# Moving a mixture-of-experts tail from six groups of 111 tokens to five of 128 through ten small SBUF-to-SBUF copies

## The chip, the cores and the metric

One Trainium2 chip, one core. The metric is device time in microseconds; a launch of this kernel is one execution of the program below.

## The reference, cut to what matters

Sixteen images become 16 x 37 = 592 tokens of 256 numbers. Attention inside each image, a residual and a layer norm give h1; eight experts of inner width 1024 follow, of which each token uses two; a residual and a second layer norm give the output.

```python
h = tokens(x)                                       # (16, 37, 256)
h = layernorm(h + attention(h))                     # h1
logits = h @ gate                                   # 8 experts
weights, selected = top_k(logits, 2); weights = softmax(weights)
g, u = h @ w1[e], h @ w3[e]                         # for every expert e
eo = (silu(g) * u) @ w2[e]
out = layernorm(h + sum over the two chosen e of weights[e] * eo)
```

## The kernel before

Everything is one program with instruction streams written out by hand for five engines; semaphores order them, and no planner moves anything.

**Groups.** Up to the experts the tokens lie in NG = 6 groups of GT = 111 tokens (three whole images; the last group has 37), a token a partition. `h1_x` (L182) holds h1 and two index columns for each token; `choice_w` (L218, the weights of the two choices) and `last_w` (L223, what the last two experts in turn owe a token) are small tiles in the same layout.

**Experts.** The experts are taken in eight turns, most loaded first, with room for WIDTH = 208, 208, 176, 168, 160, 156, 144, 128 tokens (L37). GpSimd has scattered every h1 row twice into `x_rows` in DRAM, sorted by expert. For turn p, SyncE loads `w1` and `w3` (L430, L431, 1 MiB each), then the rows of the expert (`load_x`, L455, a 2 x HALF_W[p] row copy onto HALF_W[p] partitions), then `w2` (L434, 1 MiB). These loads for turn p + 2 are issued in turn p (L463 to L473): `w1` and `w3` when the gate and up products of turn p are done (`s_gu_mm`), the rows after that, `w2` when the down products of turn p are done (`s_y_mm`). SyncE is one in-order queue. TensorE does, per turn, `gates(p)` (L782, 64 matmuls), the transposes of the next turn's rows (`next_rows(p + 1)`, L765, which waits for those rows at L857), and the down products (L871). After it `y_rows` (L773) transposes the turn's result, ScalarE copies it to `y_sb`, and GpSimd scatters it to DRAM (L563), turns 0 to 5 to `home_rows`, turn 6 to `late_rows`.

**The last turn** stays on chip. `select_last` (L1265) compares the token's place in the last expert (`place_last`, made in turn 0 by `in_turn`) with 1 to 128 and so makes the 0/1 matrix `sel`, group by group, at the end of turn 3. TensorE transposes `sel` after the gates of turn 7 (L882, bf16), ScalarE copies that to `selT` (L1050); the down products of turn 7 (L890) give `y_last`, and `placed` (L919) multiplies `selT` by `y_last`, which puts each row at its token.

**The tail** runs over the six groups. SyncE reads `y_tok` (both home rows of each token, L478) once the scatters of turns 0 to 5 have landed, and `late_tok` (L485) once that of turn 6 has. VectorE makes `sum_first` (L1374) and `sum_second` (L1381), twelve in all, three ahead of turn 7 and eight between its `hid` products (L1406); then `late_sum` (L1395), six; then, for each group, the last sum out of PSUM (L1461), statistics (L1186), aggregate (L1191), reciprocal (L1196); ScalarE takes the root (L967) and normalises groups 0 to 3 (L973), with a shift made by GpSimd (L534), VectorE normalises the last two (L1223). Each group of 111 rows is stored in two parts, 96 and 15 rows (32 and 5 for the last, `parts`, L387); SyncE issues eight of the twelve stores (L507) and ScalarE four (L1080). `choice_weights` (L1346) runs at the end of turn 4 and raises `s_last_w`.

Between turn 7 and the tail each engine reads one number and branches (`further_passes`, L368) over a part that handles an overfull expert; it isn't entered.

The last part of SyncE's loop, into which the change puts its copies:

```python
for p in range(E):
    par = p % 2
    if p + 2 < E:
        e = expert_at(p + 2)
        sp.wait_ge(s_gu_mm, MT * p + MT)
        load_w13(e, par)
        if p > 0:
            sp.wait_ge(s_y_dram[(p - 1) % 2], 16 * ST * ((p + 1) // 2))
        load_x(p + 2, e)
        sp.wait_ge(s_y_mm, p + 1)
        load_w2(e, par)
```

Of the kernel before, what the change touches and what calls it, by code (L numbers as in the profile page):

```python
# [20 lines left out]
TOK = B * T  # L21
D = 256
# [23 lines left out]
TANH_IN = 3  # L46
HOME_COL, LATE_COL, XW = D, D + 1, D + 2
REGION = 640
# [3 lines left out]
SUMS_AHEAD = 3  # L52
# [6 lines left out]
BY_SYNC = 2  # L59
# [22 lines left out]
V_W = V_POS + DT * T  # L82

# [30 lines left out]
def vit_layer(nc, patches, tok_w, vecs, attn_w, bf, gate, w1, w3, w2, consts, out):  # L114
# [8 lines left out]
    with ExitStack() as ctx:  # L123
# [19 lines left out]
        iota = cst[0:GT, C_IOTA:C_IOTA + SLOTS]  # L143
        spare = cst[:, C_SLOT:C_SLOT + 2]
# [37 lines left out]
        h1_x = sb("h1_x", [GROUP_P[0], NG, XW])  # L182
# [30 lines left out]
        place_last = sb("place_last", [GT, NG])  # L213
# [4 lines left out]
        choice_w = sb("choice_w", [GT, 2, NG])  # L218
# [4 lines left out]
        last_w = sb("last_w", [GT, 2, NG])  # L223
# [16 lines left out]
        y_tok = patch_sb[0:GROUP_P[0]].rearrange("p h k t -> p (h k t)")[:, 0:NG * 2 * D].rearrange("p (g k d) -> p g k d", g=NG, k=2)  # L240
        late_tok = sb("late_tok", [GROUP_P[0], NG, D])
        mix = sb("mix", [GT, NG, D])
        mix2 = v_sb
        mix3 = resid
        out_sb = pre
# [79 lines left out]
        s_y_tok = [sem(f"s_y_tok{g}") for g in range(NG)]  # L325
        s_late_tok = [sem(f"s_late_tok{g}") for g in range(NG)]
# [59 lines left out]

        def parts(g):  # L387

            whole = GROUP[g] // 16 * 16
            return (0, whole), (whole, GROUP[g])  # L390
# [23 lines left out]
        def _(sp):  # L414
# [68 lines left out]
            for g in range(NG):  # L483
                n = GROUP_P[g]
                sp.dma_start(late_tok[0:n, g], y_late[DUMP + g * GT:DUMP + g * GT + n, :]).then_inc(s_late_tok[g], 16)  # L485

            sp.wait_ge(s_most, 1)
            with further_passes(sp):
                with sp.Fori(0, E) as e:
                    for c in range(PASSES):  # L490
                        n = e * PASSES + c
                        if c == 0:
                            all_stored(sp)
                        sp.dma_start(w13_sb[:, 0, 0, :], w1[bass.ds(e, 1)].rearrange("o p c -> (o p) c")).then_inc(o_w, 16)
                        sp.dma_start(w13_sb[:, 0, 1, :], w3[bass.ds(e, 1)].rearrange("o p c -> (o p) c")).then_inc(o_w, 16)
                        sp.dma_start(w2_sb[:, 0], w2[bass.ds(e, 1)].rearrange("o p m d -> (o p) m d")).then_inc(o_w, 16)
                        sp.dma_start(xg[:, 0], x_parts[bass.ds(e, 1), c * SLOTS:(c + 1) * SLOTS, :].rearrange("o (t p) c -> p (o t) c", p=SLOT_T)).then_inc(o_w, 16)
# [3 lines left out]
                sp.wait_ge(s_mix, NG)  # L501
                token_rows(lambda g: o_y_tok)

            for g in range(NG):
                finished(sp, g, s_out, s_out_late)
# [7 lines left out]
        def _(pool):  # L513
# [63 lines left out]
            with further_passes(pool):  # L577
                for g in range(NG):
                    pool.wait_ge(s_y_tok[g], 16)
# [11 lines left out]
            shifts(range(BY_VECTOR[0]), s_rstd2, s_shift2)  # L591
# [3 lines left out]
        def _(pe):  # L595
# [284 lines left out]
            for g in range(NG):  # L880
                n = GROUP[g]
                last = pe.transpose(bank[0:w, 7, :].bitcast(BF16)[:, g * 128:g * 128 + n], sel[0:n, g, :], ident_b[0:n, 0:n])  # L882
# [34 lines left out]
            def placed(g, m, both):  # L917

                last = pe.matmul(bank[0:GROUP[g], g % 4, m * 128:(m + 1) * 128], selT[:, g, 0:GROUP[g]], y_last[:, m * 128:(m + 1) * 128], start=True, stop=True)  # L919
                if both:  # L920
                    last.then_inc(s_last_mm, 1)
# [6 lines left out]
            for g in range(NG):  # L928
                n = GROUP[g]
# [8 lines left out]
        def _(act):  # L938
# [110 lines left out]
            for g0, g1, n in ((0, NG - 1, GT), (NG - 1, NG, GROUP[NG - 1])):  # L1049
                last = act.activation(selT[:, g0:g1, 0:n],  # L1050
                                      bank[0:WIDTH[LAST], 7, :].bitcast(BF16)[:, g0 * 128:g1 * 128].rearrange("p (g c) -> p g c", c=128)[:, :, 0:n],
                                      ACT.Copy)
            last.then_inc(s_selT, 1)
# [18 lines left out]
            for g in range(NG + 1):  # L1072
                if g < NG:
                    root(g, s_mv2, s_std2)
                if g >= 1 and g - 1 not in BY_VECTOR:
                    normalise(g - 1, mix2, out_sb, s_shift2, s_out)
# [7 lines left out]
        def _(dve):  # L1084
# [17 lines left out]
            def tables():  # L1102
# [4 lines left out]
                dve.tensor_copy(ident_b[:], cst[0:GT, C_ID:C_ID + GT]).then_inc(s_const, 1)  # L1107
# [157 lines left out]
            def select_last():  # L1265

                w = WIDTH[LAST]
                for g in range(NG):
                    last = dve.tensor_scalar(sel[:, g, :], iota[:, 0:w], place_last[:, g:g + 1], None, ALU.is_equal)
                last.then_inc(s_sel, 1)  # L1270
# [99 lines left out]
            def sum_first(g, arrived, count, partly):  # L1370

                n = GROUP[g]
                dve.wait_ge(arrived[g], count)
                dve.scalar_tensor_tensor(out=mix2[0:n, g, :], in0=y_tok[0:n, g, 0, :], scalar=choice_w[0:n, 0, g:g + 1],  # L1374
                                         in1=h1[0:n, g, :], op0=ALU.mult, op1=ALU.add).then_inc(partly, 1)

            def sum_second(g, partly, done):

                n = GROUP[g]
                dve.wait_ge(partly, g + 1)  # L1380
                dve.scalar_tensor_tensor(out=mix[0:n, g, :], in0=y_tok[0:n, g, 1, :], scalar=choice_w[0:n, 1, g:g + 1],  # L1381
# [9 lines left out]
            def late_sum(g):  # L1391

                n = GROUP[g]
                dve.wait_ge(s_late_tok[g], 16)
                dve.scalar_tensor_tensor(out=mix3[0:n, g, :], in0=late_tok[0:n, g, :], scalar=last_w[0:n, 0, g:g + 1],  # L1395
                                         in1=mix[0:n, g, :], op0=ALU.mult, op1=ALU.add).then_inc(s_mix3, 1)

            for p in range(E):
# [29 lines left out]
            for k in range(SUMS_AHEAD + MT, 2 * NG):  # L1428
                early_sum(k)

            with further_passes(dve):
# [14 lines left out]
                dve.wait_ge(o_y_tok, 16 * NG)  # L1446
                dve.memset(last_w[:], 0.0).then_inc(o_slot, 1)
                dve.wait_ge(o_slot, 1)
                for g in range(NG):
                    sum_first(g, (o_y_tok,) * NG, 16 * NG, o_partly)  # L1450
                    sum_second(g, o_partly, o_mix)
                dve.wait_ge(o_mix, NG)

            dve.wait_ge(s_mix, NG)
            for g in range(NG):
                late_sum(g)
            for g in range(NG):
                n = GROUP[g]
                dve.wait_ge(s_last_mm, g + 1)
                dve.wait_ge(s_mix3, g + 1)  # L1460
                dve.scalar_tensor_tensor(out=mix2[0:n, g, :], in0=bank[0:n, g % 4, 0:D], scalar=last_w[0:n, 1, g:g + 1],  # L1461
                                         in1=mix3[0:n, g, :], op0=ALU.mult, op1=ALU.add).then_inc(s_mix2, 1)
                if g >= 1:
                    aggregate(g - 1, s_mv2)
                if g >= 2:
                    one_over_std(g - 2, s_std2, s_rstd2)
                residual(g, mix2, s_mix2)
            one_over_std(NG - 2, s_std2, s_rstd2)
            aggregate(NG - 1, s_mv2)
# [47 lines left out]
```

## Time and profile before

| | us |
|---|---|
| median of 3 runs | 186.57 |
| lowest, highest | 185.43, 187.21 |
| the profiled execution, whole | 187.26 |
| its span, first to last instruction | 185.4 |

The span is what the trace covers; 1.9 us lie around it. The profile's views give each instruction's start and duration, the engine's idle time before it and what ended that, the share of time in which the 16 DMA engines moved packets, and the chain of work that ended last. "SPq" is SyncE issuing a DMA; "PEld" is TensorE's weight load.

### The profile page before, as it was taken

The page shows a single profiled execution, that of the slowest core. Times are in us where ns is not written, and L with a number is a line of the kernel's source. Part 1 is how long each engine was busy: PE and PEld are TensorE (multiplying, and loading weights), DVE is VectorE, ACT ScalarE, POOL GpSimd, SP SyncE. Part 2 cuts the span into 40 slices and gives each one's busy share as a digit, 9 for nine tenths or more (in the row PEclk, how much of TensorE's full clock was granted, in tenths as well). Part 3 has the DMA queues.
Part 4 walks back from the last instruction along what each step waited for, and adds up shares of the span by engine and source line. Part 5 has one row for each costly group of instructions (what it writes and reads, how often), then busy time and mean ns, then how long its engine had stood idle before and what let it go on. Part 6 is the DMA issues. An engine that isn't in the chain of part 4 may idle for free.

```text
span 185.4 us, 3063 instructions
## 1 busy us (share of the span) xinstructions
PE 174.7 (94%) x1119; PEld 159.1 (86%) x1121; DVE 74.0 (40%) x282; ACT 49.3 (27%) x142; POOL 38.7 (21%) x57
## 2 busy tenths in 40 slices
PE   7799999999999999899999999999999999999950
PEld 3577788848687999799999999999999999999930
DVE  0041785589554223222312502412402302347794
ACT  3000013958201220132033113213213114133273
POOL 6000372015047750040004004003003004003010
PEclk9999999999589999999999999999999999999996
DMA  6999999981004992992794297298198298451404
GB/s 141 323 412 337 381 384 374 384 345 66 0 25 106 417 403 57 340 357 106 256 363 148 58 415 265 42 394 318 38 398 310 50 413 287 121 164 50 125 16 115
DMA packets 14354, 43.16 MB, mean 233 GB/s; under 512 B 1967, under 2 KB 6386, under 8 KB 11138
## 3 DMA queue, kind: packets, MB, share of 16 engines
q1 hardware_dynamic: 13022, 40.40, 60.9%
q0 software_dynamic: 1216, 2.51, 4.1%
q8 instruction: 9, 0.15, 0.3%
q10 hardware_dynamic: 100, 0.05, 0.1%
q14 instruction: 7, 0.06, 0.1%
HBM read 32.59 MB, written 10.36 MB: 232 GB/s over the span
## 4 chain that ended last, share of the span: by engine, by line
PE 86%; DVE 6%; DMA 2%; issue 2%; SPq 1%; ACT 0%; DVEq 0%; POOLq 0%; POOL 0%; ACTq 0%
PE bank L782 40%; PE bank L871 18%; PE bank L613 5%; PE bank L624 4%; PE bank L644 3%; DMA patch_sb<-patches 2%; PE bank L599 2%; PE bank L757 2%; PE bank L702 2%; PE bank L773 2%; PE bank L765 1%; PE bank L654 1%; DVE resid L1395 1%; PE bank L723 1%; DVE v_sb L1461 1%
## 5 line engine op out<-in xcount | busy, mean ns | idle before, releaser
L782 PE MATMUL bank<-xT,w_sb 128*128 128x208 f32 (+6 forms) x512 | 76.0, 307 | 0.9 <-DVE xT L1297 0.8
L782 PEld LDWEIGHTS bank<-xT,w_sb 128*128 128x128 f32 x512 | 73.8, 190 | 1.4 <-DVE xT L1297 0.9
L1406 DVE TENSOR_TENSOR hid<-gated,bank 128x208 f32<-128x208 f32 (+6 forms) x64 | 21.1, 330 | 74.4 <-ACT gated L1038 74.4
L871 PE MATMUL bank<-hid,w_sb 128*128 128x208 f32 (+5 forms) x224 | 34.6, 312 | 0.0
L1038 ACT ACTIVATE gated<-bank 128x208 f32<-128x208 f32 (+6 forms) x64 | 19.9, 311 | 52.4 <-PE bank L782 52.4
L871 PEld LDWEIGHTS bank<-hid,w_sb 128*128 128x128 f32 x224 | 33.2, 190 | 0.1
L563 POOL DMA_INDIRECT home_rows<-y_sb,home_idx x12 | 11.6, 966 | 77.3 <-ACT y_sb L1029 75.5
L613 PE MATMUL bank<-patch_sb,tok_w_sb 128*128 128x288 f32 x48 | 12.7, 423 | 1.2 <-DMA patch_sb<-patches 1.2
L613 PEld LDWEIGHTS bank<-patch_sb,tok_w_sb 128*128 128x128 f32 x48 | 9.5, 201 | 4.6 <-DMA patch_sb<-patches 2.1
L1019 ACT ACTIVATE yT<-bank 128x416 f32<-128x416 f32 (+5 forms) x7 | 3.2, 461 | 33.1 <-PE bank L871 33.1
L599 PE MATMUL bank<-warm_b 128*128 128x512 bf16 x21 | 8.8, 523 | 1.4 <-DVE warm_b L1093 1.2
L624 PE MATMUL bank<-hT,attn_w_sb 128*128 128x296 f32 x32 | 8.1, 412 | 0.0
L1134 DVE SCALAR_TENSOR_TENSOR rope_t<-bank,vec,cst 128x296 f32<-128x296 f32 x16 | 7.3, 520 | 1.6 <-PE bank L624 1.6
L551 POOL DMA_INDIRECT x_rows<-h_x,row_idx x6 | 5.8, 967 | 9.6 <-DVE row_idx L1291 8.1
L624 PEld LDWEIGHTS bank<-hT,attn_w_sb 128*128 128x128 f32 x32 | 6.1, 190 | 1.9
L985 ACT ACTIVATE vf_w<-bank 128x512 f32<-128x512 f32 x1 | 0.6, 597 | 25.1 <-PE bank L636 25.1
L525 POOL TENSOR_TENSOR qk<-rope_t 128x296 f32<-128x296 f32 x4 | 3.3, 813 | 19.1 <-DVE rope_t L1134 19.1
L534 POOL TENSOR_SCALAR shift<-mv,rstd 111x1 f32<-111x1 f32 x8 | 2.1, 267 | 24.4 <-DVE rstd L1196 24.4
L757 PEld LDWEIGHTS bank<-rope_t,h_x 111*128 111x128 f32 (+1 forms) x24 | 5.6, 246 | 1.1 <-DVE rope_t L1263 0.7
L757 PE MATMUL bank<-rope_t,h_x 111*128 111x208 f32 (+1 forms) x24 | 6.3, 421 | 0.0
L551 POOL DMA_INDIRECT x_rows<-patch_sb,row_idx x6 | 5.6, 936 | 1.8 <-issue 1.8
L644 PE MATMUL bank<-vf_w,hT 128*111 128x256 f32 (+1 forms) x24 | 5.9, 380 | 0.0
(142 smaller groups left out, 163.0 us busy)
## 6 DMA issues: line engine op xcount, KB each, us to landing
w_sb<-w SPq DMA_DIRECT2D x24, 1024.0 KB, 6.9
x_rows<-blank SPq DMA_DIRECT2D x1, 5160.0 KB, 28.5
patch_sb<-patches SPq DMA_DIRECT2D x5, 288.0 KB, 5.2
home_rows<-y_sb SPq DMA_DIRECT2D x4, 320.0 KB, 7.6
patch_sb<-home_rows SPq DMA_DIRECT2D x5, 224.0 KB, 4.0
attn_w_sb<-attn_w SPq DMA_DIRECT2D x1, 1024.0 KB, 8.1
late_rows<-y_sb SPq DMA_DIRECT2D x2, 320.0 KB, 10.5
late_tok<-late_rows SPq DMA_DIRECT2D x5, 112.0 KB, 2.1
```

Source lines behind the costliest of these rows:

```text
L551: pool.indirect_dma_start(x_dram[:, :], bass.IndirectOffsetOnAxis(row_idx[0:n, k, g:g + 1], 0), rows[0:n, g, :], None).then_inc(s_x_rows, 16)
L563: pool.indirect_dma_start(rows[:, :], bass.IndirectOffsetOnAxis(home_idx[0:h, p, t, :], 0), y_sb[0:h, par, t, :], None).then_inc(s_y_dram[ ...
L599: pe.matmul(bank[:, banks[k % len(banks)], :], warm_b[:, 0:128], warm_b[:], start=True, stop=True)
L613: last = pe.matmul(bank[:, 2 * half + m, 0:HALF_P], tok_w_sb[:, k, m * 128:(m + 1) * 128], patch_sb[:, half, k, :], start=(k == 0), stop=( ...
L624: last = pe.matmul(bank[:, 4 * (1 - half) + 2 * w + eo, 0:HALF_T], attn_w_sb[:, w, k, eo * 128:(eo + 1) * 128], hT[:, k, half * HALF_T:(ha ...
L644: last = pe.matmul(bank[0:n, VALUE_BANK[g // 2], (g % 2) * D:(g % 2 + 1) * D], hT[:, k, cols(g)], vf_w[:, k, :], start=(k == 0), stop=(k = ...
L757: last = pe.matmul(bank[:, 5 + m, 0:SLOTS], h1[0:n, g, m * 128:(m + 1) * 128], sel0[0:n, g, :], start=(g == 0), stop=(g == NG - 1))
L782: last = pe.matmul(bank[:, m % 4, which * SLOTS:which * SLOTS + width], w13_sb[:, par, which, c0:c0 + 128], x[:, k, 0:width], start=(k == ...
L871: last = pe.matmul(bank[:, 4, m * w:(m + 1) * w], w2_sb[:, par, t, m * 128:(m + 1) * 128], hid[:, t, 0:w], start=(t == 0), stop=(t == MT - 1))
L1038: act.activation(gated[:, m % 2, 0:w], bank[:, m % 4, 0:w], ACT.Silu).then_inc(s_silu, 1)
L1134: last = dve.scalar_tensor_tensor(out=per_image(rope_t[:, n % 2, j, :], T), in0=per_image(bank[:, b0 + eo, 0:HALF_T], T), scalar=vec[:, (V ...
L1406: dve.tensor_tensor(hid[:, m, 0:w], gated[:, m % 2, 0:w], bank[:, m % 4, SLOTS:SLOTS + w], ALU.mult).then_inc(s_hid, 1)
```

## The change

The tail's group becomes 128 tokens: TG = 5, TAIL = 128, 128, 128, 128, 80. So h1, the two weights, the two last weights and the place are put side by side in one row of 261 floats (`h1_row`, 1,044 bytes), and SyncE copies these rows from the six groups into `tok_row` (which lies in the space of `qk`) by ten DMAs, of 111, 17, 94, 34, 77, 51, 60, 68, 43 and 37 rows, in turn 4 behind `load_w2`. `select_last` moves from the end of turn 3 to the end of turn 6 and waits for these copies. All tiles and loops of the tail run over five groups; the tail's buffers are their own now. Two early sums instead of three stand ahead of turn 7. Each group is stored by one DMA, all by SyncE.

```diff
+SHARES_TURN = 4
+PIECES = 10
+SHARE_COL, LAST_SHARE_COL, LAST_PLACE_COL, ROW_W = XW, XW + 2, XW + 4, XW + 5
+TG = -(-TOK // 128)
+TAIL = [min(128, TOK - g * 128) for g in range(TG)]
-SUMS_AHEAD = 3
+SUMS_AHEAD = 2
+def pieces():
+    for g in range(NG):
+        t = g * GT
+        while t < g * GT + GROUP[g]:
+            end = min((t // 128 + 1) * 128, g * GT + GROUP[g])
+            yield g, t - g * GT, t // 128, t % 128, end - t
+            t = end
...
-        h1_x = sb("h1_x", [GROUP_P[0], NG, XW])
+        h1_row = sb("h1_row", [GROUP_P[0], NG, ROW_W])
+        h1_x = h1_row[:, :, 0:XW]
-        choice_w = sb("choice_w", [GT, 2, NG])
+        choice_w = h1_row[0:GT, :, SHARE_COL:SHARE_COL + 2].rearrange("p g k -> p k g")
+        tok_row = qk[:].rearrange("p a b t -> p (a b t)")[:, 0:TG * ROW_W].rearrange("p (g c) -> p g c", c=ROW_W)
-        sel = sb("sel", [GT, NG, WIDTH[LAST]], BF16)
-        selT = sb("selT", [WIDTH[LAST], NG, GT])
+        sel = sb("sel", [128, TG, WIDTH[LAST]], BF16)
+        selT = sb("selT", [WIDTH[LAST], TOK])
...
                     load_w2(e, par)
+                if p == SHARES_TURN:
+                    sp.wait_ge(s_last_w, 1)
+                    for g, p0, tg, q0, n in pieces():
+                        sp.dma_start(tok_row[q0:q0 + n, tg, :], h1_row[p0:p0 + n, g, :]).then_inc(s_tok_row, 16)
             def token_rows(done):
-                for g in range(NG):
-                    n = GROUP_P[g]
-                    sp.dma_start(y_tok[0:n, g], homes[g * GT:g * GT + n]).then_inc(done(g), 16)
+                for g, n in enumerate(TAIL):
+                    sp.dma_start(y_tok[0:n, g], homes[g * 128:g * 128 + n]).then_inc(done(g), 16)
...
-                for p0, p1 in parts(g)[0:2 if g < BY_SYNC else 1]:
-                    sp.dma_start(out_rows[g * GT + p0:g * GT + p1, :], out_sb[p0:p1, g, :]).then_inc(s_out_dram, 16)
-            sp.wait_ge(s_out_dram, 16 * 2 * NG)
+                sp.dma_start(out_rows[g * 128:g * 128 + n, :], out_sb[0:n, g, :]).then_inc(s_out_dram, 16)
+            sp.wait_ge(s_out_dram, 16 * TG)
...
             def select_last():
-                w = WIDTH[LAST]
-                for g in range(NG):
-                    last = dve.tensor_scalar(sel[:, g, :], iota[:, 0:w], place_last[:, g:g + 1], None, ALU.is_equal)
+                dve.wait_ge(s_tok_row, 16 * PIECES)
+                for g, n in enumerate(TAIL):
+                    last = dve.tensor_scalar(sel[0:n, g, :], iota_last[0:n, :], tok_row[0:n, g, LAST_PLACE_COL:LAST_PLACE_COL + 1], None, ALU.is_equal)
                 last.then_inc(s_sel, 1)
...
-                if p == 3:
+                if p == SHARES_TURN:
+                    choice_weights()
+                if p == LATE:
                     select_last()
-                if p == 4:
-                    choice_weights()
...
-            for g in range(BY_SYNC, NG):
-                finished(act, g, s_out, s_out_late)
-                p0, p1 = parts(g)[1]
-                act.dma_start(out_rows[g * GT + p0:g * GT + p1, :], out_sb[p0:p1, g, :]).then_inc(s_out_dram, 16)
```

## Rows read from the trace of the kernel before

**Rows 1.** The page: span, busy time by engine.
```profile
span 185.4 us, 3063 instructions
PE 174.7 (94%) x1119; PEld 159.1 (86%) x1121; DVE 74.0 (40%) x282; ACT 49.3 (27%) x142; POOL 38.7 (21%) x57
```

**Rows 2.** The chain that ended last, 153 us on: start, us, what.
```profile
153.35 5.88 PE bank L782 x48
159.23 0.39 PE bank L765 x4
159.62 4.12 PE bank L871 x32
```

**Rows 3.** Issues of SyncE, 120 us on, in order of time.
```profile
137.52 0.34 SPq L434 DMA_DIRECT2D w_sb<-w  x1
...
146.58 0.33 SPq L430 DMA_DIRECT2D w_sb<-w  x1
...
147.57 0.75 SPq L455 DMA_DIRECT2D xg<-x_rows  x1
```

**Rows 4.** Tail, all engines, in order of time.
```profile
173.95 2.46 DVE L1395 SCALAR_TENSOR_TENSOR resid<-late_tok,last_w,mix 111x256 f32<-111x256 f32 x6 [1.10 <-issue]
...
175.49 0.28 ACT L1056 ACTIVATE y_last<-bank 128x128 f32<-128x128 f32 x1 [1.51 <-PE bank L890]
...
176.33 0.48 DVE L1461 SCALAR_TENSOR_TENSOR v_sb<-bank,last_w,resid 111x256 f32<-111x256 f32 x1
...
180.57 0.46 DVE L1461 SCALAR_TENSOR_TENSOR v_sb<-bank,last_w,resid 37x256 f32<-37x256 f32 x1
...
182.57 0.41 DVE L1223 TENSOR_SCALAR pre<-v_sb,mv,rstd 37x256 f32<-37x256 f32 x1
```

**Rows 5.** Last store of ScalarE's queue.
```profile
183.39 0.31 ACTq L1080 DMA_DIRECT2D out<-pre  x1
```

**Rows 6.** Bf16 transposes of sel, by line: durations, first and last start.
```profile
L882 PEld LDWEIGHTS bank<-ident_b,sel x6: 93/98/100, 171.0 to 171.5; 111*128 111x128 bf16 x5, 37*128 37x128 bf16 x1
```

**Rows 7.** DMA issues of the page: KB each, us to landing.
```profile
w_sb<-w SPq DMA_DIRECT2D x24, 1024.0 KB, 6.9
...
late_tok<-late_rows SPq DMA_DIRECT2D x5, 112.0 KB, 2.1
```

**Rows 8.** DMA packets of the ring q1 in 147:158.4, 132.5:145 and 119:131.
```profile
q1 hardware_dynamic: 576, 3.28, 79.0%
...
xg<-x_rows SPq DMA_DIRECT2D x1, 129.0 KB, 7.4
...
q1 hardware_dynamic: 588, 3.29, 70.1%
...
q1 hardware_dynamic: 601, 3.31, 72.7%
```

**Rows 9.** Stretches: us, busy by engine (count), TensorE clock, DMA share, GB/s.
```profile
143.00:144.00 1.00, 1.00 (x10) 1.00 (x9) 0.32 (x1) 0.30 (x1) 0.60 (x1) 1.00 0.38 129
...
150.00:152.00 2.00, 2.00 (x18) 2.00 (x17) 0.00 (x0) 0.47 (x2) 0.00 (x0) 1.00 0.99 418
...
162.00:162.50 0.50, 0.50 (x7) 0.50 (x6) 0.47 (x2) 0.00 (x0) 0.00 (x0) 1.00 1.09 367
...
182.50:183.00 0.50, 0.00 (x0) 0.00 (x0) 0.44 (x2) 0.00 (x0) 0.00 (x0) 0.52 0.50 144
```

**Rows 10.** SyncE's issues around the blanking of x_rows.
```profile
13.17 0.41 SPq L439 DMA_DIRECT2D x_rows<-blank  x1
13.62 20.05 SPq L444 DMA_DIRECT2D home_rows<-y_sb  x4
```

**Rows 11.** VectorE at turn 3's end and between turns 6 and 7.
```profile
L1269 DVE TENSOR_SCALAR sel<-cst,place_last x6: 275/276/277, 119.9 to 120.9; 111x128 bf16<-111x128 f32 x6
...
161.74 0.48 DVE L1374 SCALAR_TENSOR_TENSOR v_sb<-patch_sb,choice_w,h_x 111x256 f32<-111x256 f32 x1 [1.52 <-DMA patch_sb<-home_rows]
...
164.97 0.29 DVE L1406 TENSOR_TENSOR hid<-gated,bank 128x128 f32<-128x128 f32 x1 [1.57 <-ACT gated L1038]
```

More of the change, by code:

```diff
@@ L58 @@
 BY_VECTOR = (NG - 2, NG - 1)
-BY_SYNC = 2
+TAIL_BY_VECTOR = (TG - 2, TG - 1)
 WARM = 6
@@ L324, in vit_layer @@
         s_selT = sem("s_selT")
-        s_y_tok = [sem(f"s_y_tok{g}") for g in range(NG)]
-        s_late_tok = [sem(f"s_late_tok{g}") for g in range(NG)]
+        s_tok_row = sem("s_tok_row")
+        s_y_tok = [sem(f"s_y_tok{g}") for g in range(TG)]
+        s_late_tok = [sem(f"s_late_tok{g}") for g in range(TG)]
         s_last_w = sem("s_last_w")
@@ L577, in _ @@
             with further_passes(pool):
-                for g in range(NG):
+                for g in range(TG):
                     pool.wait_ge(s_y_tok[g], 16)
@@ L589, in _ @@
                     pool.sem_inc(o_scatters, 1)
-            shifts(range(BY_VECTOR[0]), s_rstd2, s_shift2)
+            for g in range(TAIL_BY_VECTOR[0]):
+                n = TAIL[g]
+                pool.wait_ge(s_rstd2, g + 1)
+                pool.tensor_scalar(shift2[0:n, g:g + 1], mv2[0:n, g, 0:1], rstd2[0:n, g:g + 1], -1.0,
+                                   ALU.mult, ALU.mult).then_inc(s_shift2, 1)
         @block.tensor
@@ L879, in _ @@
             pe.wait_ge(s_sel, 1)
-            for g in range(NG):
-                n = GROUP[g]
+            for g, n in enumerate(TAIL):
                 last = pe.transpose(bank[0:w, 7, :].bitcast(BF16)[:, g * 128:g * 128 + n], sel[0:n, g, :], ident_b[0:n, 0:n])
@@ L917, in placed @@
             def placed(g, m, both):
-                last = pe.matmul(bank[0:GROUP[g], g % 4, m * 128:(m + 1) * 128], selT[:, g, 0:GROUP[g]], y_last[:, m * 128:(m + 1) * 128], start=True, stop=True)
+                last = pe.matmul(bank[0:TAIL[g], g % 4, m * 128:(m + 1) * 128], selT[:, g * 128:g * 128 + TAIL[g]], y_last[:, m * 128:(m + 1) * 128], start=True, stop=True)
                 if both:
@@ L927, in _ @@
                     placed(g, m, m == DT - 1)
-            for g in range(NG):
-                n = GROUP[g]
+            for g, n in enumerate(TAIL):
                 if g >= 4:
@@ L1048, in _ @@
             act.wait_ge(s_selT_mm, 1)
[L1049 to L1053, printed above, removed]
+            act.activation(selT[:], bank[0:WIDTH[LAST], 7, :].bitcast(BF16)[:, 0:TOK], ACT.Copy).then_inc(s_selT, 1)
             for m in range(DT):
@@ L1070, in _, with tail_root, tail_normalise @@
                     act.wait_ge(o_y_dram, 16 * ST * (n + 1))
[L1072 to L1076, printed above, removed]
-            for g in range(BY_SYNC, NG):
-                finished(act, g, s_out, s_out_late)
-                p0, p1 = parts(g)[1]
-                act.dma_start(out_rows[g * GT + p0:g * GT + p1, :], out_sb[p0:p1, g, :]).then_inc(s_out_dram, 16)
+            def tail_root(g):
+                n = TAIL[g]
+                act.wait_ge(s_mv2, g + 1)
+                act.activation(std2[0:n, g:g + 1], mv2[0:n, g, 1:2], ACT.Sqrt, bias=eps_col[0:n, :]).then_inc(s_std2, 1)
+            def tail_normalise(g):
+                n = TAIL[g]
+                act.wait_ge(s_shift2, g + 1)
+                act.activation(out_sb[0:n, g, :], mix2[0:n, g, :], ACT.Identity, scale=rstd2[0:n, g:g + 1],
+                               bias=shift2[0:n, g:g + 1]).then_inc(s_out, 1)
+            tail_root(0)
+            for g in range(TG):
+                if g + 1 < TG:
+                    tail_root(g + 1)
+                if g not in TAIL_BY_VECTOR:
+                    tail_normalise(g)
         @block.vector
@@ L1391, in late_sum @@
             def late_sum(g):
-                n = GROUP[g]
+                n = TAIL[g]
                 dve.wait_ge(s_late_tok[g], 16)
-                dve.scalar_tensor_tensor(out=mix3[0:n, g, :], in0=late_tok[0:n, g, :], scalar=last_w[0:n, 0, g:g + 1],
+                dve.scalar_tensor_tensor(out=mix3[0:n, g, :], in0=late_tok[0:n, g, :], scalar=tok_row[0:n, g, LAST_SHARE_COL:LAST_SHARE_COL + 1],
                                          in1=mix[0:n, g, :], op0=ALU.mult, op1=ALU.add).then_inc(s_mix3, 1)
@@ L1422, in _ @@
                     choices()
-                if p == 3:
+                if p == SHARES_TURN:
+                    choice_weights()
+                if p == LATE:
                     select_last()
-                if p == 4:
-                    choice_weights()
-            for k in range(SUMS_AHEAD + MT, 2 * NG):
+            for k in range(SUMS_AHEAD + MT, 2 * TG):
                 early_sum(k)
@@ L1444, in _ @@
                         dve.wait_ge(o_y_dram, 16 * ST * (n + 1))
-                dve.wait_ge(o_y_tok, 16 * NG)
-                dve.memset(last_w[:], 0.0).then_inc(o_slot, 1)
+                dve.wait_ge(o_y_tok, 16 * TG)
+                dve.memset(tok_row[:, :, LAST_SHARE_COL:LAST_SHARE_COL + 2], 0.0).then_inc(o_slot, 1)
                 dve.wait_ge(o_slot, 1)
-                for g in range(NG):
-                    sum_first(g, (o_y_tok,) * NG, 16 * NG, o_partly)
+                for g in range(TG):
+                    sum_first(g, (o_y_tok,) * TG, 16 * TG, o_partly)
@@ L1451, in _, with tail_statistics @@
                     sum_second(g, o_partly, o_mix)
-                dve.wait_ge(o_mix, NG)
-            dve.wait_ge(s_mix, NG)
-            for g in range(NG):
+                dve.wait_ge(o_mix, TG)
+            dve.wait_ge(s_mix, TG)
+            for g in range(TG):
                 late_sum(g)
-            for g in range(NG):
-                n = GROUP[g]
+            def tail_statistics(g):
+                n = TAIL[g]
+                dve.wait_ge(s_mix2, g + 1)
+                dve.bn_stats(stats2[0:n, g, :], mix2[0:n, g, :]).then_inc(s_link, 1)
+                linked[0] += 1
@@ L1459, in _ @@
+            for g, n in enumerate(TAIL):
                 dve.wait_ge(s_last_mm, g + 1)
                 dve.wait_ge(s_mix3, g + 1)
-                dve.scalar_tensor_tensor(out=mix2[0:n, g, :], in0=bank[0:n, g % 4, 0:D], scalar=last_w[0:n, 1, g:g + 1],
+                dve.scalar_tensor_tensor(out=mix2[0:n, g, :], in0=bank[0:n, g % 4, 0:D], scalar=tok_row[0:n, g, LAST_SHARE_COL + 1:LAST_SHARE_COL + 2],
                                          in1=mix3[0:n, g, :], op0=ALU.mult, op1=ALU.add).then_inc(s_mix2, 1)
```

84 lines of the change are left out of this document (51 added, 33 removed).

## The prediction

> **What bounds the kernel now.** I read the page first: TensorE is busy in 94% of a span of 185.4 us [rows 1]. Then the chain of waits: it is TensorE's gates, transposes and down products, each starting where the one before ends; at 159.23 us the transposes of the last turn's rows follow the gates of turn 6 directly, and the down products follow them [rows 2]. Whatever delays one of these moves the end one for one. Then the tail in order of time: the last products give way at 175.5 us to ScalarE's copy, then VectorE carries the path from 176.33 us, group after group, to 182.98 us (182.57 + 0.41) [rows 4], and the span ends 2.4 us later with the landing of the stores. The last of these is ScalarE's 5-row store, issued at 183.39 us [rows 5], because its queue runs behind. So there are two places where time can be won or lost: the tail, and TensorE's unbroken chain.
>
> **The tail, part by part.** (a) The transposes of `sel` are five, not six; a weight load of one is 0.10 us [rows 6], and they stand on TensorE's path: -0.1. (b) Late sums: 2.46 us for six, 0.41 each [rows 4]. One fewer, and one early sum fewer behind the last `hid` product, free VectorE by 0.8 to 0.9 us earlier. But its first sum out of PSUM then waits for the product placed with `y_last`, whose copy ends at 175.77 (175.49 + 0.28) [rows 4]: two fp32 products follow, so about 176.2 less the 0.1 of (a). Of 0.9 us I count 0.2, (a) included. (c) In the last loop six groups start between 176.33 and 180.57 us: 0.85 us each, whether the group has 111 or 37 tokens (0.48 and 0.46 us) [rows 4]. So one group fewer is worth 0.85, and 128 partitions instead of 111 cost nothing. (d) Twelve stores become five. VectorE's last result would be there at 182.98 - 0.2 - 0.85 = 181.93 us, and the one store of 80 rows follows at once, against 183.39 - 182.98 = 0.4 us behind it now. The late rows of 112 rows land 2.1 us after issue [rows 7], so the end is 181.95 + 2.1 + 0.3 (SyncE's last instructions) = 184.3: the tail gives 1.1 us, between 0.9 (landing as slow as 2.4) and 1.5 (the whole 0.4 besides the 1.05). The reads of home rows and late rows are five instead of six, of 128 rows; VectorE has 1.5 us of idle time before the first and 1.6 us before its first product of turn 7 [rows 11], so nothing there is on the path.
>
> **select_last moved.** Five operations of 0.28 us [rows 11], at most 1.4 us, go between the copy of turn 7's rows, which follows their transposes (done at 159.62 [rows 2]), and the first early sum, which waits for its home rows until 161.74 us. It fits into idle time; if the home rows were early, there is still the 1.6 us before 164.97. Behind it queue the early sums and the `hid` products on which ScalarE's and TensorE's turn 7 rests, so it must not start later than about 162.5 us. Cost 0. `choice_weights` stays in its turn; its strided outputs are of 6 to 12 elements and off the path: 0. The wider `ident_b` copy, under 0.05.
>
> **The ten copies.** SyncE issues them behind `w2` at 137.9 us [rows 3]; ten issues of some 0.45 us end at 142.4, and its next work, `w1` and `w3` of the last turn, comes at 146.58. By issue time alone they cost nothing, and 0.62 MB over 16 DMA engines would take under 2 us. The question is on how many of the 16 they run. The ring's packets tell: between 147 and 158.4 us it has 576 packets, of which 384 are three weight loads in 8 KiB pieces, 128 the expert's rows, and 64 are left, one closing packet for each engine used: 3 x 16 and 16. In the two turns before (72 and 78 partitions) the same subtraction leaves 588 - 384 - 144 = 60 and 601 - 384 - 156 = 61 [rows 8]: the row load then used 12 and 13 engines. 64, 72, 78 give 16, 12, 13: the largest number up to 16 that divides the rows. So the copies of 111, 17, 94, 34, 77, 51, 60, 68, 43 and 37 rows run on 3, 1, 2, 2, 11, 3, 15, 4, 1 and 1 engines, with 37, 17, 47, 17, 7, 17, 4, 17, 43 and 37 rows on each. If every DMA begins with the same engine, that one carries 243 rows; if they begin at random, the busiest carries perhaps 60 to 90; evenly it would be 37. No row tells which engines they are. I take the first, since an issue whose only property is its own shape has nothing to start elsewhere from.
> The Trainium skill (DMA: Bandwidth & Descriptors, section "Why a DMA increments its semaphore by 16 and not by 1") gives the same rule for k and adds that SyncE's and ScalarE's DMAs take the lowest-numbered k engines; the packet counts agree with the first half, and no row here shows the second. By it the sum would be the one of 243 rows.
>
> A row of 1,024 bytes passes at 367 GB/s over 16 engines when only such rows move [rows 9], so 1,044 bytes take 46 ns: 243 x 46 ns = 11.2 us. The engine is free of `w2` at about 143.2 us (137.52 + 6.9 less some 1.2 for the closing [rows 3, 7]; the DMA share falls to 0.38 in 143:144 [rows 9]), and the scatter of turn 4 takes 0.3 us of it. The copies end at 154.7. Only then does this engine turn to its sixteenth of `w1` and `w3` of turn 7 (131 KB at 418 / 16 = 26 GB/s [rows 9] = 5.0 us, and 0.5 for the scatter of turn 5): 160.2; then the rows of turn 7, issued behind: 160.6, landed at about 161.6. Now they land at 155.0 (147.57 + 7.4 [rows 3, 8]) and are needed at 159.23 [rows 2]. TensorE stands 2.4 us. The bounds: without the concentration 0; at the 90 ns of twice this row time, since no row here moves SBUF to SBUF, 243 x 90 = 21.9 us and a stall of 13. I take 46 ns, the row of the same size, and 1.5 to 5 us as what small errors allow. Long queues hold SyncE too: its first store behind the 2,560 packets of the blanking took 18.6 of the 20.05 us [rows 10]. Here SyncE would be held to about 152 us, but the crowded engine sets the landing either way. The stall is short of what lowered the clock: TensorE's last product ended at 178.97 us and the clock fell only in 182.5:183 (0.52) [rows 9]. The waiting copies themselves are landed by 156, before `select_last` at 160.
>
> **Sum.** 185.4 - 1.1 + 2.4 = 186.7 us of span, +1.3. The profiled execution, 187.26, would be 188.6; it stands 0.7 above the median of the runs shown, so on their scale 186.57 + 1.3 = **187.9 us**.
>
> **Rivals.**
> 1. *The copies spread, or begin on different engines.* For it: nothing in the rows names the engines. The busiest then has at most 90 rows, 4.1 us, done at 147.6, before `w1` of turn 7 starts to move. No stall: 184.3 of span, 185.5 on the median's scale, a faster kernel by 0.6%.
> 2. *A row from SBUF to SBUF takes longer* (60 to 90 ns), on the crowded engine. For it: no such row in the trace; against it: reads and writes of 1 KB rows both pass at about this rate. From 60 ns the stall is 5.8 us and above 3.5 us of idling the clock may fall to its lower level, 0.50, during the down products of turn 6 (4.12 us of work [rows 2]), another 2 us: 191 to 194, and 200 at 90 ns.
> 3. *select_last comes late*, because the copies land after 162 us: then VectorE holds turn 7, and the time adds to rival 2's only from 68 ns a row; below that it is hidden.
> 4. *The tail gives less:* the stores land late since they are larger; 0.3 us at most, within the range.
>
> **Chances.** Forecast, a stall of 1.5 to 5 us: 0.52; rival 1: 0.30; rival 2 with 3: 0.15; other 0.03. A measurement of this kernel can tell about 1% (1.9 us) from no change. The forecast's own range is 187.0 to 190.5, same in two thirds of it; rival 1 is mostly same, faster in a third of its cases (if the tail gives 1.5 us and more); rival 2 is slower. Faster 0.12, same 0.52, slower 0.36. The range, 185.2 to 190.9, takes in rival 1 and the lower part of rival 2.
>
> **What would show it.** Right: q1 closing packets 43 for the ten copies; a wait of TensorE at L765 for `x_rows` of turn 7, 2 to 3 us, at 159 us; `load_w13` of turn 7 issued at about 152 instead of 146.6; the last loop with five starts 0.85 us apart, beginning 0.2 us earlier relative to the last product; one store as the last DMA. Wrong: no idle time at L765 (rival 1), or a gap above 5 us with a lower clock behind it (rival 2), or VectorE idle at `select_last` on `tok_row` (rival 3). If the loop's pace changes with 128 partitions, (c) is wrong.

## The result, and the profile after

The changed kernel takes 190.72 us (median of 6 runs, 189.58 to 191.01), the kernel before 185.84 (six runs, 183.91 to 187.21): ratio 1.0255, 95% interval 1.0215 to 1.0296, some 4.7 us slower. The forecast was +1.3 us. Executions of a kernel that took over 1.5% more than its fastest one are left out of the ratios, so a ratio is not always the quotient of the two medians beside it. The profiled execution of the changed kernel took 189.99 us with a span of 187.9.

One correction ahead: the description of the change gives a row of 261 floats. It is 263 (256 + 2 index columns + 2 + 2 + 1), 1,052 bytes; the trace has 592 packets of that size.

The chain of waits from 155 us on, to be read against [rows 2]:

```profile
149.36 11.78 DMA xg<-x_rows
161.14 0.04 issue
161.18 0.46 PE bank L792 x4
161.64 5.79 PE bank L898 x32
167.43 0.89 PE bank L809 x8
```

The gates of turn 6 ended at 157.75. The transposes of turn 7's rows (L792, L765 before) started at 161.18, released by the load of these rows, which now takes 11.8 us from issue to landing instead of 7.4 [rows 8] ("PEld" below is the weight load of the same products). And the down products of turn 6 (L898) take 5.79 us, not 4.12 [rows 2]. The waits, longest in total, name the same:

```profile
PEld bank L792 <- DMA xg<-x_rows: 3.6, 1, 3.6
PE bank L792 <- DMA xg<-x_rows: 3.4, 1, 3.4
```

What the DMA engines and the clock did meanwhile (stretch, busy time by engine, granted clock, DMA share, GB/s):

```profile
147.00:148.00 1.00, 1.00 (x10) 1.00 (x9) 0.00 (x0) 0.00 (x0) 0.00 (x0) 1.00 0.14 45
...
158.00:159.00 1.00, 0.00 (x0) 0.00 (x0) 0.30 (x1) 0.08 (x1) 0.00 (x0) 1.00 1.05 432
159.00:160.00 1.00, 0.00 (x0) 0.00 (x0) 0.00 (x0) 0.00 (x0) 0.00 (x0) 1.00 0.46 178
160.00:161.00 1.00, 0.00 (x0) 0.00 (x0) 0.00 (x0) 0.00 (x0) 0.00 (x0) 1.00 0.07 25
161.00:162.00 1.00, 0.82 (x7) 0.75 (x8) 0.33 (x1) 0.00 (x0) 0.00 (x0) 1.00 0.37 95
162.00:163.00 1.00, 1.00 (x7) 1.00 (x6) 1.00 (x6) 0.00 (x0) 0.00 (x0) 0.64 0.89 293
163.00:164.00 1.00, 1.00 (x6) 1.00 (x6) 0.08 (x1) 0.00 (x0) 0.00 (x0) 0.50 1.01 343
164.00:165.00 1.00, 1.00 (x6) 1.00 (x6) 0.51 (x2) 0.00 (x0) 0.00 (x0) 0.50 0.84 246
165.00:166.00 1.00, 1.00 (x7) 1.00 (x7) 0.46 (x1) 0.00 (x0) 0.00 (x0) 0.66 0.76 224
```

In 160:161, while TensorE waits, the DMA share is 0.07 and 25 GB/s move: one engine of sixteen at its full pace (an engine's part of 418 GB/s is 26 [rows 9]). In 147:148, with only the copies left, it is 0.14, about two. In 162:163, a microsecond after work has begun again, the granted clock falls from 1.00 (2.4 GHz) to 0.50 (1.2 GHz), where it stays until 165:166, and the down products pay 1.67 us (5.79 less 4.12).

SyncE's issues, against [rows 3]:

```profile
136.43 10.58 SPq L496 DMA_DIRECT2D qk<-h_row  x10
148.31 0.39 SPq L449 DMA_DIRECT2D w_sb<-w  x1
148.81 0.37 SPq L450 DMA_DIRECT2D w_sb<-w  x1
149.36 0.77 SPq L474 DMA_DIRECT2D xg<-x_rows  x1
```

The ten issues hold SyncE until 147.0. Against the kernel before, the rows of turn 7 are issued 3.3 us late: turn 6 runs 1.5 us earlier here (`w2` of turn 6 is issued at 136.04 against 137.52), so 147.57 [rows 3] would be 146.1. That lateness by itself would not make TensorE wait: 149.36 + 7.4 = 156.8, still 1 us ahead of 157.75. The wait comes from the longer time between issue and landing, 11.8 us.

The tail, against [rows 4]:

```profile
162.02 1.06 DVE L1300 TENSOR_SCALAR sel<-cst,qk 128x128 bf16<-128x128 f32 x5
...
179.81 0.48 DVE L1518 SCALAR_TENSOR_TENSOR mix<-bank,qk,mix 128x256 f32<-128x256 f32 x1 [0.81 <-PE bank L945]
...
183.21 0.46 DVE L1518 SCALAR_TENSOR_TENSOR mix<-bank,qk,mix 80x256 f32<-80x256 f32 x1
...
185.21 0.41 DVE L1512 TENSOR_SCALAR out_sb<-mix,mv,rstd 80x256 f32<-80x256 f32 x1
```

The first sum out of PSUM waits for the placed product now, as forecast; five groups start 0.85 us apart (3.40 over four steps), and the span ends 2.3 us after the last result (185.62). From the first gates product of turn 7 to the end it is 20.5 us (167.43 to 187.9) against 21.7 (163.73 to 185.4): the tail gives 1.2.

The parts add up to -1.2 + 3.4 + 1.7 = +3.9 us on this execution; the medians say some 4.7 to 4.9. The two spans differ by only 2.5 us because turn 4's down products began 1.5 us later in the profiled execution of before (the kernel before spread over 183.7 to 187.8 us in all its executions, and the profiled one, 187.26, is among the long ones).

### The profile page after: what moved, and what is told of

It reads as the page before. It is cut to its first block, busy times and chain, and to the rows that moved or that the text cites. A ratio compares the mean times of both kernels' runs of the same rounds, so it can differ in the third digit from the quotient of the medians.

```text
span 187.9 us, 3041 instructions
## 1 busy us (share of the span) xinstructions
PE 174.6 (93%) x1114; PEld 158.8 (85%) x1116; DVE 71.8 (38%) x274; ACT 48.4 (26%) x139; POOL 38.4 (20%) x56
## 3 DMA queue, kind: packets, MB, share of 16 engines
q1 hardware_dynamic: 13581, 41.02, 61.6%
## 4 chain that ended last, share of the span: by engine, by line
PE 64%; DMA 12%; SPq 8%; POOL 6%; issue 4%; DVE 4%; ACT 0%; POOLq 0%; ACTq 0%; DVEq 0%
PE bank L809 25%; PE bank L898 13%; DMA xg<-x_rows 8%; POOL x_rows L574 6%; SPq L496 5%; PE bank L640 5%; PE bank L651 4%; PE bank L671 3%; DMA patch_sb<-patches 2%; DMA x_rows<-patch_sb,row_idx 2%; PE bank L916 2%; PE bank L729 2%; PE bank L626 1%; PE bank L681 1%; PE bank L792 1%
## 5 line engine op out<-in xcount | busy, mean ns | idle before, releaser
L898 PE MATMUL bank<-hid,w_sb 128*128 128x208 f32 (+5 forms) x224 | 36.2, 323 | 0.0
L898 PEld LDWEIGHTS bank<-hid,w_sb 128*128 128x128 f32 x224 | 34.9, 199 | 0.1
L586 POOL DMA_INDIRECT home_rows<-y_sb,home_idx x12 | 11.6, 965 | 76.4 <-ACT y_sb L1054 74.6
L574 POOL DMA_INDIRECT x_rows<-h_row,row_idx x6 | 5.9, 978 | 9.3 <-DVE row_idx L1322 7.8
L792 PE MATMUL bank<-cst,xg 104*128 104x104 f32 (+6 forms) x28 | 3.2, 237 | 3.7 <-DMA xg<-x_rows 3.7
L792 PEld LDWEIGHTS bank<-cst,xg 104*128 104x128 f32 (+6 forms) x28 | 2.8, 140 | 4.2 <-DMA xg<-x_rows 4.2
L1328 DVE COPY xT<-bank 128x416 f32<-128x416 f32 (+6 forms) x7 | 3.4, 492 | 7.7 <-PE bank L792 7.7
```

Source lines behind the costliest of these rows:

```text
L574: pool.indirect_dma_start(x_dram[:, :], bass.IndirectOffsetOnAxis(row_idx[0:n, k, g:g + 1], 0), rows[0:n, g, :], None).then_inc(s_x_rows, 16)
L586: pool.indirect_dma_start(rows[:, :], bass.IndirectOffsetOnAxis(home_idx[0:h, p, t, :], 0), y_sb[0:h, par, t, :], None).then_inc(s_y_dram[ ...
L792: last = pe.transpose(bank[:, 5, (k * ST + t) * h:(k * ST + t + 1) * h], xg[0:h, buf, t, k * 128:(k + 1) * 128], cst[0:h, C_ID:C_ID + h])
L898: last = pe.matmul(bank[:, 4, m * w:(m + 1) * w], w2_sb[:, par, t, m * 128:(m + 1) * 128], hid[:, t, 0:w], start=(t == 0), stop=(t == MT - 1))
```

## The experiments

Each ratio is against the kernel before, on the same chip. **Theory A**: a copy whose row count has few divisors runs on few engines, always the same, and what is queued behind it on the busiest engine is late. **Theory A'**: one engine for such a copy, but the next one each time. **Theory B**: SyncE is held by issuing the copies, and what it issues next is late. **Theory C**: the bytes themselves.

### Alone: the copies without the tail, and copies that differ only in their row count

`copies_only` adds the ten copies, of h1's 1,032-byte rows, to the kernel before; nobody reads them.

```diff
                     load_w2(e, par)
+                if p == 4:
+                    sp.wait_ge(s_last_w, 1)
+                    for g, p0, tg, q0, n in pieces():
+                        sp.dma_start(copied[q0:q0 + n, tg, :], h1_x[p0:p0 + n, g, :]).then_inc(s_copy, 16)
```

> Kernel before plus the ten copies alone (rows of 1,032 bytes, into the dead space of qk, nobody reads them); tail untouched. Theory A and B: the whole loss is there, 3.4 us of waiting and 1.7 us of slower down products, ratio 1.025 to 1.03 (5 us). If the tail's new form or select_last's place costs something of its own, the ratio stays below 1.02.

Measured: 190.16 us, ratio 1.0299 [1.0241, 1.0357]; TensorE waits 3.2 us for the rows. So the loss is the copies', and the tail and `select_last` have no part in it. In the profiled execution (188.06 us) the clock stayed up, at 1.00 (2.4 GHz), and the down products took 4.12 us:

```profile
160.33 4.12 PE bank L888 x32
```

```profile
161.00:162.00 1.00, 1.00 (x11) 1.00 (x10) 0.00 (x0) 0.00 (x0) 0.00 (x0) 1.00 1.10 305
```

The kernel's other executions took 189.76 to 191.18, at a mean granted clock of 0.972 to 0.980 against 0.989. So the clock's share is not there every time; that the others paid it is likely, but no trace of theirs was kept.

`four_61` and `four_64` put four copies in the same place:

```diff
+                    for g in range(4):
+                        sp.dma_start(copied[0:61, g, :], h1_x[0:61, g, :]).then_inc(s_copy, 16)
```

> Kernel before plus four copies of 61 rows (1,032 bytes each) behind w2 in turn 4, nobody reads them; tail untouched. 61 has no divisor up to 16 but 1. Theory A (such a copy runs on one engine, and always on the same): 244 rows on one engine, the rows of turn 7 land on 15 engines in time and on one some 3 us late, TensorE waits 2.5 to 3.5 us at the transposes; ratio 1.015 to 1.03. Theory A' (one engine each, but the next one each time): 61 rows, 3 us, no wait, ratio 1.00. Theory B (SyncE's issue time): four issues are 2 to 3 us, SyncE is free before turn 5's gates are done; no wait, ratio 1.00.

> The same with 64 rows a copy, 256 rows in all, 12 more than in the other. Theory A and A': 16 engines, 16 rows each, 0.8 us; no wait, ratio 0.998 to 1.003. Theory C (bytes from SBUF to SBUF beside the weights cost time): same wait as with 61 rows.

Measured: 61 rows 191.33 us, ratio 1.031 [1.0232, 1.0387]; 64 rows 185.68, ratio 1.0003 [0.996, 1.0046]. More rows, and no cost. These lines show how they ran: the pages' count of the ring's packets, with 61 rows and with 64 (the kernel before has 13,022),

```profile
q1 hardware_dynamic: 13270, 40.65, 61.2%
```

```profile
q1 hardware_dynamic: 13342, 40.66, 62.7%
```

that is +248 = 244 rows + 4 closing packets, one for each copy, and +320 = 256 rows + 64; and the stretches of the 61-row kernel:

```profile
145.40:146.40 1.00, 1.00 (x9) 1.00 (x9) 0.76 (x3) 0.04 (x1) 0.00 (x0) 1.00 0.07 24
146.40:147.40 1.00, 1.00 (x10) 1.00 (x9) 0.00 (x0) 0.00 (x0) 0.00 (x0) 1.00 0.07 22
...
160.60:161.60 1.00, 0.00 (x0) 0.00 (x0) 0.00 (x0) 0.00 (x0) 0.00 (x0) 1.00 0.07 25
```

One engine's share, 0.07, is all that moved; on four engines it would be 0.25. The packets of the trace say the same without a gap: the 244 rows went through one after another, from 142.7 to 155.0 us, so all four copies stood on the same engine. With 64 rows a copy, 256 rows were through in 2.9 us, 142.0 to 144.9. A' fell, and C with the 64 rows. TensorE waited 3.8 us at the transposes, and here the clock fell again:

```profile
162.00:163.00 1.00, 1.00 (x7) 0.88 (x6) 0.43 (x1) 0.00 (x0) 0.00 (x0) 0.50 0.86 292
```

SyncE was held as well, its four issues took 9.38 us instead of 2.90 with 64 rows, so the pair of runs alone doesn't separate A from B. The time from the rows' issue to their landing does:

```profile
149.54 12.15 DMA xg<-x_rows
```

Issued at the same late moment, with the 7.4 us of [rows 8] they would have landed at 156.9, 1 us ahead of need (161.73 - 3.8 = 157.9). What released TensorE was the one late engine, as 160.6:161.6 shows. The Trainium skill (DMA: Bandwidth & Descriptors, section "Why a DMA increments its semaphore by 16 and not by 1") says that a DMA from SyncE or ScalarE runs on the lowest-numbered k engines, k being the number that it uses; this run agrees as far as "the same one each time", and no row shows its number.

### The order of two loads

```diff
-                    load_w13(e, par)
+                    if p != LAST - 2:
+                        load_w13(e, par)
...
                     load_x(p + 2, e)
+                    if p == LAST - 2:
+                        load_w13(e, par)
```

> Changed kernel, only the order of two loads is turned round in turn 5: the rows of turn 7 are issued ahead of w1 and w3 of turn 7. Theory A: on the crowded engine the rows no longer stand behind 131 KB of weights (5 us), land at about 156, and the wait at the transposes (157.8) goes; w1 and w3 land at about 161 on that engine, needed at about 162.3, so the wait goes altogether or to under 0.5 us; ratio 0.993 to 0.997. Theory B: rows are issued 1 us earlier only; a wait of some 2.4 us stays, ratio about 1.015. Theory C: little changes.

Measured: 184.58 us, ratio 0.9943 [0.9895, 0.9992], no wait of TensorE for the rows. The chain of the profiled execution has no gap:

```profile
154.06 5.88 PE bank L812 x48
159.94 0.39 PE bank L795 x4
160.33 4.12 PE bank L901 x32
164.44 0.89 PE bank L812 x8
```

The crowded engine is as crowded as before (the copies' rows went through from 144.2 to 156.5 us, 12.3 us, against 12.4), SyncE is held as long (10.76 us), and the time is back: the rows no longer stand behind 131 KB of weights on that engine. The weights themselves are needed 4.5 us later than the rows. The run shows that the order of the two loads is what costs, but not which theory holds: the expectation kept a wait for B, and yet rows that start late but have no weights ahead of them are in time under B too, as `spread_rows_first` below shows.

### The copies cut over all engines

```diff
-PIECES = 10
+PIECES = 20
...
+                        whole = n // 16 * 16
+                        for a, b in ((0, whole), (whole, n)):
+                            sp.dma_start(tok_row[q0 + a:q0 + b, tg, :], h1_row[p0 + a:p0 + b, g, :]).then_inc(s_tok_row, 16)
```

> Changed kernel, each of the ten copies cut in two: the rows up to a multiple of 16, and the rest of 1 to 15 rows (20 copies; the busiest DMA engine then has 32 + 10 = 42 rows instead of 243). Theory A (one engine's queue): the last turn's rows land before they are needed, no wait of TensorE at the transposes of turn 7's rows, down products of turn 6 back at 4.1 to 4.5 us, time 1.2 us under the kernel before (ratio 0.993). Theory B (SyncE is held by issuing the copies, and the loads start late for that): twenty issues hold it longer, the wait of 3.4 us stays or grows, ratio 1.025 or more. Theory C (the bytes moved beside the weights): same bytes, wait unchanged.

Measured: 190.18 us, ratio 1.0318 [1.0236, 1.0399]; a miss for A. Here B decides. SyncE:

```profile
136.12 14.77 SPq L498 DMA_DIRECT2D qk<-h_row  x20
152.21 0.36 SPq L449 DMA_DIRECT2D w_sb<-w  x1
```

```profile
153.24 7.61 DMA xg<-x_rows
```

Twenty issues of 0.74 us hold SyncE until 150.9, and the weights of turn 7 start 3.9 us later than with ten copies. The copies are through at 151.7, before these weights start, and the rows take the usual 7.6 us: only their start is late. The wait of TensorE is 3.5 us, but its shape is another one: in the stretch before it ends, all engines are busy, not one.

```profile
159.00:160.00 1.00, 0.00 (x0) 0.00 (x0) 0.00 (x0) 0.00 (x0) 0.00 (x0) 1.00 1.19 371
160.00:161.00 1.00, 0.11 (x1) 0.11 (x2) 0.00 (x0) 0.00 (x0) 0.00 (x0) 1.00 0.87 297
161.00:162.00 1.00, 1.00 (x6) 0.88 (x7) 0.50 (x2) 0.00 (x0) 0.00 (x0) 0.54 0.99 410
```

So the cure for one mechanism brought the other. With both edits together:

> The twenty evenly cut copies with the rows of turn 7 issued ahead of its weights. With twenty copies no engine was behind the others (the rows landed within 0.5 us on all 16), but SyncE was held by 14.8 us of issues and the weights of turn 7 started 3.9 us later than with ten. Theory B for that kernel: rows issued first at about 151 land at 153.5, weights at about 160.5 against a need at 162: no wait, ratio 0.993 to 0.998. If the wait stays, SyncE's hold isn't what cost there.

Measured: 185.55 us, ratio 0.9997 [0.9952, 1.0041]. The wait at the transposes is gone, as B says, but the ratio lies above the 0.993 to 0.998 that was expected (the interval reaches into it). The trace shows two losses in turn 7, some 1.6 us together against `rows_first`:

```profile
162.81 1.13 PE L814 MATMUL bank<-xT,w_sb 128*128 128x128 f32 x8 [0.89 <-issue]
```

```profile
DVE mix L1410 <- DMA patch_sb<-home_rows: 6.6, 1, 6.6
...
ACT gated L1068 <- DVE hid L1442: 2.0, 1, 2.0
```

First, TensorE stands 0.89 us before the gates of turn 7. The profile names no releaser, but `w3` of turn 7, issued at 153.87, landed 8.9 us later, at 162.8, and that is when the gates start: the weights are still late. Second, the reads of the home rows, behind these weights and the scatter of turn 5, hold VectorE until 166.0, and the `hid` products, and ScalarE and TensorE behind them, lose another 0.7 us.

### The clock

```diff
             def next_rows(p):
+                if p == LAST:
+                    keep_warm(12, (7,))
                 pe.wait_ge(s_xg[p], 16)
```

> Changed kernel, 12 warm-up matmuls (bf16, 512 columns, 0.22 us each at the full clock, 2.6 us) put ahead of the wait for turn 7's rows. If the idling of 3.4 us is what lowered the clock in the down products of turn 6 (5.79 us against 4.12), they are back at 4.1 to 4.3 us and the ratio falls by 0.009 against the changed kernel (1.0255 to about 1.016), the landing of the rows being unchanged. If the clock fell for another reason, or the slower products come from DMA traffic, nothing changes.

Measured: 187.58 us, ratio 1.0164 [1.0106, 1.0223], 0.009 under the changed kernel, as expected. The warm-up products filled 2.75 us of the gap, a wait of 0.4 was left, and the down products took 4.12 us, with the clock at 1.00 (2.4 GHz):

```profile
155.99 2.75 PE L626 MATMUL bank<-warm_b 128*128 128x512 bf16 x12
159.16 0.45 PE L792 MATMUL bank<-cst,xg 64*128 64x64 f32 x4 [0.41 <-DMA xg<-x_rows]
159.54 4.19 PE L900 MATMUL bank<-hid,w_sb 128*128 128x144 f32 x32
```

The rows landed 11.6 us after their issue, as before, so the slower products were the clock's, and the idling lowered it.

### Another engine issues, and the better versions

`pool_copies` takes the ten copies out of SyncE's loop and puts them ahead of GpSimd's scatter of turn 4.

```diff
+                if p == SHARES_TURN:
+                    pool.wait_ge(s_last_w, 1)
+                    for g, p0, tg, q0, n in pieces():
+                        pool.dma_start(tok_row[q0:q0 + n, tg, :], h1_row[p0:p0 + n, g, :]).then_inc(s_tok_row, 16)
                 scatter(p)
```

> Changed kernel, the ten copies issued by GpSimd ahead of the scatter of turn 4 instead of by SyncE. SyncE isn't held (w1 of turn 7 issued when the gates of turn 5 are done) and the weights have a ring without copies. Theory A, strict (an engine is an engine, whoever queues): the crowded engine still takes 243 rows, now in turn with the weights, and the rows of turn 7 land some 2 to 4 us early or late of need; ratio 0.995 to 1.015. If GpSimd's copies are cut over all engines, no wait at all: ratio 0.993. Against it: ten issues of about 1 us delay the scatter of turn 4 by 5 us, and with it the issue of turn 7's rows (about 148.5), still in time.

Measured: 184.54 us, ratio 0.9962 [0.9926, 0.9998]. No wait at the transposes, SyncE free. Ten issues took 5.30 us, half of what I had put, and the scatter of turn 4 was issued hardly later; its landing held the issue of turn 7's rows by 1.4 us, without a cost:

```profile
132.40 5.30 POOL L597 DMA_DIRECT2D qk<-h_row  x10 [5.04 <-DVE h_row L1385]
138.93 0.97 POOL L582 DMA_INDIRECT home_rows<-y_sb,home_idx  x1 [1.23 <-issue]
```

They also started 3 us earlier than SyncE's against turn 4's down products (1.8 us behind their start, not 4.8), since they needn't stand behind `w2`. And GpSimd's copies are cut otherwise. The trace has their rows in packets of up to 4,208 bytes, four rows, several at a time, and all 592 were through between 136.8 and 144.1 us. In 138:139 the queue of GpSimd's DMAs was moving packets for 56.7% of the time of 16 engines, nine engines' worth:

```profile
q0 software_dynamic: 105, 0.14, 56.7%
```

How much the earlier start alone would have given was not tested.

Two of the versions without a wait once more, and both edits together:

> The changed kernel with GpSimd's copies once more, in five rounds. With no wait at the transposes the tail's gain of 1.1 to 1.3 us is all that is left: 0.993 to 0.994 against the kernel before. The earlier three rounds gave 0.9962 [0.9926, 0.9998]; if the ratio settles above 0.997, GpSimd's ten issues cost part of the gain elsewhere.

> The changed kernel with the rows of turn 7 issued ahead of its weights, in five rounds: 0.993 to 0.995, as before (0.9943 [0.9895, 0.9992]).

> Both edits. Neither leaves a wait to remove, so nothing adds up: 0.993 to 0.995. If the rows' early issue, which here has to wait for the scatter of turn 4 (landed at 146.9 behind GpSimd's copies), holds the weights of turn 7 back to 147, they land at 154.5, well ahead of 161: no cost.

Measured: 184.27 us, 0.9948 [0.9914, 0.9983]; 183.83 us, 0.9916 [0.9885, 0.9946]; 183.6 us, 0.9914 [0.9875, 0.9952], against 185.08 before. All three are faster than the kernel before, by under 1%, and than the changed one by some 3%; between them the intervals don't decide. Two are slightly better than the 0.993 that the tail's 1.2 us make of 185; the rest is within the intervals.

## Why the prediction was wrong in size

The mechanism, its place and its direction were as forecast; the forecast of 187.9 us and of "no change that can be told" were not. That 190.72 still lies in the stated 185.2 to 190.9 is no merit of the sum: it leaves out the clock, which 1.7 of the measured microseconds are. Two terms failed: the wait, 2.4 us, measured 3.4, and the clock, put at nothing, measured 1.67. By its own steps:

- **(a) to (d), the tail:** 1.1 us forecast, 1.2 measured. The loop started 0.22 us earlier relative to the first gates product of turn 7 (12.38 us behind it against 12.60), forecast 0.2 with (a) in it; one group fewer gave 0.84, forecast 0.85; 128 partitions cost nothing; from the last result to the end it was 2.28 us against 2.42.
- **select_last:** 1.06 us in idle time, no wait on the copies. Right.
- **How the copies are cut:** right. The changed kernel's ring has 13,581 packets, 559 more; 592 rows and 43 closing packets make 635, and the reads and stores of five groups make 48, 32 fewer and 4 more, which is 559.
- **Which engines:** the same one, as chosen; shown by four copies of 61 rows.
- **The wait, 2.4 us forecast, 3.4 measured.** The mis-sized term is the time of the copies on the crowded engine. Forecast times less 1.5 us, since turn 6 runs so much earlier in this profile: copies from 141.7 to 153.2, rows landed at 160.1. Measured: the first row of a copy went through at 142.0, the last at 154.4, the rows of turn 7 landed at 161.14. So the copies end 1.2 us late, the weights behind them take 0.4 more (5.9 us against 5.5), the closing 0.5 less. At 243 rows the copies cost 51 ns a row, not 46. They don't do so throughout. While two engines still work on copies, 43 to 44 rows a microsecond go through, 22 on each; with the one engine left it is 22 in 150:151, but 17 in 151:152 and 17 or 18 in each of the next two, some 58 ns a row (22 and 17 of the packets under 2 KB are rows, one is a closing packet):

```profile
DMA packets 64, 0.36 MB, mean 359 GB/s; under 512 B 1, under 2 KB 23, under 8 KB 23
DMA packets 61, 0.38 MB, mean 378 GB/s; under 512 B 0, under 2 KB 17, under 8 KB 17
```

  The weights of turn 7 began to move on the other engines at 149.3. Rows slow down in the same place, some two microseconds behind the weights' start, in `rows_first`, `warm` and `copies_only`; that the weights are the reason was not tested.
- **"The stall is short of what lowered the clock":** the step that failed outright. I took the 3.5 us between the last product and the fall in the tail [rows 9] as a bound for my 2.4; the wait was 3.4 and the clock fell, in this execution by 1.67 us, in that of `copies_only` with 3.2 not at all. With a wait near the bound the term had to be in the sum as a chance; it stood only in rival 2. The forecast's own range shows the gap too: its upper end, 190.5, is a stall of 5 us, well above that bound, and holds nothing for the clock.
- **SyncE's issues:** ten of some 0.45 us, ending at 142.4, were forecast by issue time alone, and a hold "to about 152" with the crowded engine. They took 10.58 us; SyncE was free at 147.0 (148.5 on the forecast's scale) and issued at 148.3. It didn't matter here, as said, but the step was wrong as a general statement: in `spread` the hold alone brings a wait of 3.5 us.
- **The scale:** I had three runs of before, median 186.57; over 26 later ones, on another chip, it was 185.08. By the median used with the result, 185.84, the same shift of +1.3 would have read 187.1.

Rival 1 is refuted by `four_61` and `four_64`; rival 2's slow row, 60 ns and more throughout, didn't occur (51 on average), but its second half, the clock, did; rival 3 didn't occur. What is left open: 0.8 to 1.0 us between the 3.9 of the profiled execution and the 4.7 to 4.9 of the medians. The profiled one was the second shortest of six, with a span 0.8 to 1.0 below four of the others.

## What to carry to other kernels

Cut SyncE's DMAs so that the row count is a multiple of 16, or at least has a large divisor up to 16: four copies of 61 rows cost 3.1%, 5.7 us, here and four of 64 nothing. A copy that nobody is waiting for still delays what is queued behind it on its engine, and on the queue of the engine that issues it; so put the load that is needed first, first, and count the issues too, since the issues of twenty well-cut copies cost as much as the one crowded engine behind ten badly cut ones. When a forecast wait of TensorE comes near waits behind which the clock has fallen (3.4 us here), add the price of the lower clock to it as a chance.

## What the runs showed of the hardware

- Four DMAs of 61 rows from SyncE ran on one DMA engine, the same for each: 22 to 24 GB/s, a DMA share of 0.07, 244 rows one after another in 12.4 us; four of 64 rows took 2.9 us.
- The same ten copies issued by GpSimd did not crowd one engine: all rows were through in 7.3 us against 12.4.
- A row of 1,052 bytes on the crowded engine passed at 22 a microsecond, and at 17 to 18 once the weights moved on the others.
- SyncE's ten issues of the copies took 0.6 to 1.9 us each (10.58 together), four of 61 rows 9.38, the last two 3.43 and 4.50; four of 64 rows took 2.90, 0.72 each, and a load of 128 rows some 0.45 (2.24 for five of `late_tok`). GpSimd's issues took 0.5 (5.30 for ten).
- With a wait of 3.2 us the clock stayed at its higher level (1.00, 2.4 GHz) in one profiled execution, and with 3.4, 3.5 and 3.8 it fell to its lower one (0.50, 1.2 GHz) in three others, within about a microsecond of the restart (162:163 at 0.64 in the changed kernel). The 32 down products took 4.12 us at the higher level and 5.62 to 5.79 with the fall.
